# A four-layer transformer on one core: two rounds of cross scores in flight, and the fourth layer's batches overlapped

**Profiler page.** The page is one execution under the profiler, slowest core; times in us unless marked ns, Lnnn a source line. Parts: engine busy times, 40 slices in busy tenths (PEclk is TensorE's granted clock), DMA queues, the critical chain, the costliest instruction groups (busy, mean ns, idle before and its releaser), DMA issues. The chain is left out here.

```text
span 2233.5 us, 25582 instructions
## 1 busy us (share of the span) xinstructions
PE 1881.2 (84%) x9297; PEld 1137.7 (51%) x9297; DVE 1265.1 (57%) x3366; ACT 775.1 (35%) x1211; POOL 249.3 (11%) x395
## 2 busy tenths in 40 slices
PE   5367687778778789899999999999998869899988
PEld 5135465555534454454646454464645555555545
DVE  1047866976787847858585766768473521213122
ACT  0023333233234325545464544445454222212121
POOL 1012001111011002110111111020110010000000
PEclk9877798989989898999999999999999888999979
DMA  7654222204002104212130312414100010000000
GB/s 248 53 149 92 74 47 74 49 7 106 16 3 64 44 29 133 61 53 66 29 88 17 99 23 81 113 35 104 20 4 4 34 66 1 10 1 10 0 10 10
DMA packets 76277, 118.68 MB, mean 53 GB/s; under 512 B 15867, under 2 KB 35448, under 8 KB 75640
## 3 DMA queue, kind: packets, MB, share of 16 engines
q1 hardware_dynamic: 59073, 94.23, 17.2%
q10 hardware_dynamic: 17078, 22.82, 3.9%
HBM read 74.00 MB, written 39.87 MB: 51 GB/s over the span
## 5 line engine op out<-in xcount | busy, mean ns | idle before, releaser
L1413 ACT ACTIVATE probs<-bank 128x1024 f32<-128x1024 f32 x288 | 294.6, 1023 | 357.5 <-PE bank L1085 316.2
L1640 DVE TENSOR_REDUCE nm<-bank 128x2 f32<-128x1024 f32 x256 | 311.4, 1216 | 179.8 <-PE bank L1059 178.8
L1170 PE MATMUL bank<-hR_all,weights 128*128 128x256 f32 x1024 | 254.8, 398 | 36.5 <-DVE hid L1736 29.1
L1170 PEld LDWEIGHTS bank<-hR_all,weights 128*128 128x128 f32 x1024 | 193.6, 196 | 85.0 <-DVE hid L1736 39.9
L970 PE MATMUL bank<-weights,hid 128*128 128x256 f32 x832 | 190.8, 384 | 6.6 <-DVE xn L1807 4.4
L970 PEld LDWEIGHTS bank<-weights,hid 128*128 128x128 f32 x832 | 154.5, 190 | 36.5 <-issue 7.6
L1447 ACT ACTIVATE hid<-bank,vecs 128x256 f32<-128x256 f32 x192 | 84.0, 472 | 232.6 <-PE bank L1170 232.5
L1103 PE MATMUL bank<-probs,v_aug 128*32 128x512 f32 x1024 | 146.0, 644 | 21.5 <-ACT probs L1413 20.9
L1085 PE MATMUL bank<-q_stack,k_stack 64*128 64x512 f32 x512 | 130.4, 506 | 21.7 <-ACT probs L1413 16.6
L1807 DVE SCALAR_TENSOR_TENSOR xn<-bank,pr,xn 128x256 f32<-128x256 f32 x48 | 23.2, 484 | 195.9 <-PE bank L1312 195.1
L1059 PE MATMUL bank<-k_stack,q_stack 56*128 56x512 f32 x512 | 122.0, 472 | 14.4 <-DVE nm L1640 13.1
(11 more groups left out here) (236 smaller groups left out, 2943.5 us busy)
## 6 DMA issues: line engine op xcount, KB each, us to landing
q_stack<-q_scratch SPq DMA_DIRECT2D x96, 192.0 KB, 4.6
k_stack<-k_scratch SPq DMA_DIRECT2D x96, 192.0 KB, 5.0
q_scratch<-split SPq DMA_DIRECT2D x24, 512.0 KB, 2.7
k_scratch<-split SPq DMA_DIRECT2D x24, 512.0 KB, 2.9
q_scratch<-split SPq DMA_DIRECT2D x24, 256.0 KB, 3.0
k_scratch<-split SPq DMA_DIRECT2D x24, 256.0 KB, 3.2
gate_rows<-gate_scratch SPq DMA_DIRECT2D x28, 128.0 KB, 2.9
q_stack<-m_rows SPq DMA_DIRECT2D x96, 32.0 KB
```

The source lines that it names most:

```text
L1170: ins = mm(bank[:, R + h, e * HT:(e + 1) * HT], W[L]["m1"][:, k, m * P:(m + 1) * P], hR[h][:, k, :], start=(k == 0), stop=(k == KC - 1))
L1413: act(probs[:, 2 * pair:2 * pair + 2, :], bank[:, K:K + 2, :], ACT.Exp, scale=SCALE).then_inc(p_ok.sem, 1)
L1640: ins = V.tensor_reduce(nm[:, t, 4 * g + 2 * r:4 * g + 2 * r + 2], bank[:, S:S + 2, :], AX.X, ALU.max, negate=True)
```

**Timings so far.**

| what | value |
|---|---|
| median of three runs | 2256.65 us |
| the profiled execution: time, span | 2235.25 us, 2233.5 us |
| mean granted TensorE clock | 0.916 |
| busy: TensorE, VectorE, ScalarE, GpSimd | 84%, 57%, 35%, 11% |
| TensorE in 200 to 400, 800 to 1000, 1200 to 1400 us | 152.3, 182.1, 188.5 us busy; clock 0.83, 0.94, 0.97 |
| TensorE in 1700 to 1800, 2100 to 2233 us | 79.3, 117.4 us busy; clock 0.86, 0.89 |
| TensorE's transposes of probabilities (L1140), first 760 us | 21.5 us of waits for VectorE's masked probabilities (L1724) |
| fourth layer: per-batch keys and key-query products (L1244, L1250) | 4.1 and 4.4 us busy, 32 instructions each |
| fourth layer: hidden units (L1277, L1279) | 118.9 and 74.6 us busy |

**Computes.**

```python
# layers 1 to 3, per batch: self attention (16 heads of 16), cross attention, MLP, each residual
q, k, v = split(ln(x) * scale + shift @ w_qkv)        # layer 1: windows of 128, rolled by 64
x += gate * (softmax(q k^T / 4) v @ w_so + b)
s = (query(ln(x)) @ keys(ctx)^T) / 4                   # 512 x 64 for each of 16 heads
p = softmax(top_k(s, 16)) if layer == 1 else softmax(s)
x += p @ values(ctx) @ w_co + b
x += gate * mlp(ln(x))                                 # hidden 1024
# layer 4, per batch: a soft mixture of 3 experts
h = layer_norm(x) * gamma + beta
p = softmax((h @ Wq) (ctx @ Wk)^T / 16)                # 512 x 64
mix = concat(h, p @ (ctx @ Wv), anchor)                # 3 * 256 wide
pr = softmax(mix @ router_W + router_b)                # 512 x 3
e_i = silu(mix @ e_w1[i] + e_b1[i]) @ e_w2[i] + e_b2[i]   # hidden 512
g = sigmoid(silu(mix @ gate_w1 + gate_b1) @ gate_w2 + gate_b2)
x += g * ((sum_i pr[:, i] * e_i) @ out_w + out_b)
```

**Modification.** In layers 1 to 3 the scores of round n + 1 go into the PSUM bank as soon as round n has been read from it, before round n's probabilities are made: layer 1 gets two score buffers in turn and works on them in place, layers 2 and 3 get two probability buffers. The plan's durations are set anew, its slack goes from 0.05 to 0.2, and a table `HOLD` shifts the priority of more than 50 kinds of operation. In the fourth layer the keys, the key-query products and the value transposes are made once for all batches; they, the first batch's front and part of the folds enter the plan at layer 3's end. In the loop the front of batch b + 1 is laid between the units of batch b. The normalised rows, their transposes, the probabilities and the router weights have two buffers in turn. The probabilities of one batch of a pair have zeros beside them, so the folded product reads all 128 rows where it read 64. The second expert weights are loaded behind the late weights and have a semaphore of their own.

```diff
@@ Plan.add
+        layer = layer_of(args[0]) if args else 3
+        self.behind[key] = behind + HOLD.get((engine, stage, layer), 0.0)
-SLACK = 0.05
-BEHIND = [20.0, 0.0]
+HOLD = {
+    ("A", "ev_a", 0): 40, ("A", "ev_a", 1): -60, ("A", "ev_r", 1): -60, ("A", "ex", 1): -70, ("A", "exp", 2): -100,
...
+    ("PE", "keys_x", 2): 35, ("PE", "mT", 0): 205, ("PE", "mT", 1): 5, ("PE", "mT", 2): 20, ("PE", "out_s", 0): 35,
...
+}
+SLACK = 0.2
+BEHIND = [10.0, 60.0]
@@ make_plan
+        scores(0)
         for n in range(4):
...
+            if n < 3:
+                scores(n + 1)
+            probabilities(n)
+            transposed(n)
...
+    p.add("Z", "PE", "wq", (), 0.6, done)
+    p.add("Z", "V", "wq", (), 0.7, [("PE", "wq")])
+    p.add("Z", "PE", "kx_all", (), 1.9, [])
+    p.add("Z", "A", "kx_all", (), 0.6, [("PE", "kx_all"), ("V", "v", last, 1)])
+    p.add("Z", "PE", "vT", (), 1.9, [("A", "exp", last, steps - 1, 1)])
...
@@ tensor: scores and transposes
-                    wait(px_ok[h], i, n)
+                    wait(sx_sb[h] if L == 0 else sx_max[h], i, n)
+                    wait(px_ok[h], i, n - 1)
...
+                if n < 3:
+                    wait(sx_sb[h] if L == 0 else sx_max[h], i, n + 2)
+                else:
+                    wait(px_ok[h], i, n)
+                src = p_turn(L, h, n)
@@ tensor: the fourth layer, behind the plan
+            for m in range(4):
+                hidden(0, m)
+            pe.wait_ge(anc_ps, 1)
+            folded_values(1, 0, A)
+            folded_values(1, NX, A + 1)
+            pe.wait_ge(d_late[3], 16 * N_LATE[3])
+            wait3(rm_ok3, 0, 1)
+            folded_values(0, 1, O)
+            folded_values(0, 2, X)
+            for b in range(NB):
+                for m in range(4, 2 * RC):
+                    hidden(b, m)
+                if b == 0:
+                    pe.wait_ge(vW_ok, 4)
+                    folded_values(1, 1, A)
+                    folded_values(1, 2, A + 1)
+                if b + 1 < NB:
+                    for h in range(2):
+                        tr3(b + 1, h)
+                expert(b, 0)
+                for m in range(2 * RC, 3 * RC):
+                    hidden(b, m)
+                if b + 1 < NB:
+                    sx3(b + 1)
+                hidden(b, NX * RC)
+                hidden(b, NX * RC + 1)
+                expert(b, 1)
+                if b + 1 < NB:
+                    pT_3(b + 1)
+                    expert(b, 2)
+                    router3(b + 1)
+                    gate3(b)
+                    hidden(b + 1, 0)
+                    hidden(b + 1, 1)
+                    to_out(b)
+                    hidden(b + 1, 2)
+                    hidden(b + 1, 3)
+                else:
+                    gate3(b)
+                    expert(b, 2)
+                    to_out(b)
+                out3(b)
@@ scalar
+            for e in range(NX):
+                ac.dma_start(W[3]["w2"][:, e, :, :], kxn(a["L3_xcond_e_w2"][e])).then_inc(d_ew2, 16)
@@ vector: top 16, in place in one of two score buffers
-                            i = V.match_replace(rs[:, e, :], top[:, h, e, 0, :], sc[:, e, :], -LARGE)
+                        i = V.match_replace(sc[:, e, :], top[:, h, e, step // 2, :], sc[:, e, :], -LARGE)
@@ vector: the fourth layer
+            start_sum(0)
+            for b in range(NB):
+                more = b + 1 < NB
+                if more:
+                    for h in range(2):
+                        mom3(b + 1, h)
+                    for h in range(2):
+                        norm3(b + 1, h)
+                    now3(b + 1)
+                for h in range(2):
+                    add_expert(b, 0, h)
+                if more:
+                    max3(b + 1)
+                add_expert(b, 1, 0)
+                if more:
+                    pn3(b + 1)
+                add_expert(b, 1, 1)
+                if not more:
+                    gate3(b)
+                for h in range(2):
+                    add_expert(b, 2, h)
+                if more:
+                    lg3(b + 1)
+                    pr3(b + 1)
+                    gate3(b)
+                    start_sum(b + 1)
+                out3(b)
```

More of the change, by code:

```diff
@@ L258, in core @@
             for pair in range(2):
-                p.add("CK", "PE", "keys", (i, step, pair), 0.8 if L == 0 else 0.4,
+                p.add("CK", "PE", "keys", (i, step, pair), 0.65 if L == 0 else 0.4,
                       [("S", "mget", i, g) if c == 0 and pair == 0 else None,
@@ L285, in lane @@
         residual(0, ("PE", "out_s", i, h))
         norm(1)
-        p.add(ln, "PE", "query", (i, h), 1.75, [("A", "ev_r", i, 1, h)])
+        p.add(ln, "PE", "query", (i, h), 1.92, [("A", "ev_r", i, 1, h)])
         p.add(ln, "A", "q", (i, h), 0.75, [("PE", "query", i, h)])
-        for n in range(4):
[L290 to L304, removed]
@@ new lines, in lane, with scores @@
+        top = BEHIND[0] + BEHIND[1] * h
+        def scores(n):
+            free = [("A", "q", i, h), ("G", "kbd", i)] if n == 0 else [("A", "sc_ev", i, h, 0) if L == 0 else ("V", "smax", i, h, 0)] if n == 1 else [("A", "px", i, h, n - 2)]
+            p.add(ln, "PE", "scores", (i, h, n), 1.0 if L < 2 else 1.48, free + ([("A", "px", i, 0, 3)] if STAGGER and L == 0 and h and n == 0 else []))
+            if L == 0:
+                p.add(ln, "A", "sc_ev", (i, h, n), 0.5, [("PE", "scores", i, h, n), ("V", "top_mask", i, h, n - 2)])
+            else:
+                p.add(ln, "V", "smax", (i, h, n), 1.33, [("PE", "scores", i, h, n), ("PE", "pT", i, h, n - 2)])
@@ new lines, in probabilities @@
+        def probabilities(n):
+            if L == 0:
+                p.add(ln, "V", "top_max", (i, h, n), 1.82, [("A", "sc_ev", i, h, n), ("PE", "pT", i, h, n - 1)], behind=top)
+                for m in (1, 2, 3):
+                    p.add(ln, "V", "top_more", (i, h, n, m), 1.5, [], behind=top)
+            p.add(ln, "A", "ex", (i, h, n), 0.52, [("V", "top_max" if L == 0 else "smax", i, h, n)], table="exp")
+            if L == 0:
+                p.add(ln, "V", "top_mask", (i, h, n), 0.6, [("A", "ex", i, h, n)])
@@ L777, in anchors @@
                 sp.wait_ge(hd_ok.sem, hd_ok.end(2))
+                sp.wait_ge(v_ok.sem, v_ok.end(2))
+                sp.wait_ge(vx_ok.sem, vx_ok.end(2))
                 for e in range(NX):
@@ new lines, in of_contexts, with kx_all_4, vT_4 @@
+            def of_contexts(name, bk, done):
+                for m in range(KC):
+                    for k in range(KC):
+                        ins = mm(bank[:, bk, m * CS:(m + 1) * CS], w[name][:, k, m * P:(m + 1) * P], ctxT[:, 0, k, :], start=(k == 0), stop=(k == KC - 1))
+                ins.then_inc(done.sem, 1)
+            def kx_all_4():
+                of_contexts("k", A + 1, kx_ps3)
+            def vT_4():
+                pe.wait_ge(p_ok.sem, p_ok.end(2))
+                of_contexts("v", B, vT_ps3)
@@ new lines, in kq_all_4, with folded_values @@
+            def kq_all_4():
+                pe.wait_ge(wq_ok, 1)
+                wait3(kx_ok3, 0, 1)
+                for k in range(KC):
+                    for m in range(KC):
+                        ins = mm(bank[:, B + 1, k * CS:(k + 1) * CS], wqT[:, m, k * P:(k + 1) * P], kx_all[:, m, :], start=(m == 0), stop=(m == KC - 1))
+                ins.then_inc(kq_ps, 1)
+            def folded_values(pair, e, bk):
+                for k in range(KC):
+                    lhs = vT[:, k, pair * P:(pair + 1) * P]
+                    if e < NX:
+                        ins = mm(bank[:, bk, :], lhs, w[f"w1_{e}"][:, 2 + k, :], start=(k == 0), stop=(k == KC - 1))
+                    else:
+                        ins = mm(bank[:, bk, 0:C], lhs, w["g1"][:, 2 + k, :], start=(k == 0), stop=(k == KC - 1))
+                if e == NX:
+                    for k in range(KC):
+                        ins = mm(bank[:, bk, C:C + NX], vT[:, k, pair * P:(pair + 1) * P], w["r"][:, 2 + k, :], start=(k == 0), stop=(k == KC - 1))
+                ins.then_inc(vW_ps, 1)
@@ new lines, in fold, with tr3 @@
+            def fold(e):
+                wait3(vT_ok3, 0, 1)
+                if e == NX:
+                    pe.wait_ge(kq_ok, 1)
+                folded_values(0, e, B if e == 0 else B + 1)
+            def tr3(b, h):
+                wait3(xa_ok3, b, h + 1)
+                if b == 0:
+                    wait(vx_ok, NPH - 1, 1) if h == 0 else wait(o_ok, NPH - 1, NQ)
+                elif b == 1:
+                    wait3(rm_ok3, 0, 1)
+                    pe.wait_ge(vW_ok, 6)
+                else:
+                    wait3(gs_in3, b - 2, 2)
+                transposes(x_norm[:, 2 * h:2 * h + 2, :], X if h == 0 else O, aT_ps3)
@@ new lines, in sx3, with pT_3 @@
+            def sx3(b):
+                wait3(ha_ok3, b, 2)
+                pe.wait_ge(kq_ok, 1)
+                for t in range(NT):
+                    for k in range(KC):
```

(132 more changed lines are left out.)

566 lines of the change are left out of this document (246 added, 320 removed), and 11 rows, old and new, of the table HOLD.

**Outcome.** Change in run time: -7.8%.

The changed kernel takes 2081.01 us (median of 4 runs, 2074.61 to 2096.06) against 2259.55 us for the kernel before in the same comparison: a ratio of 0.9221, 95% interval 0.9167 to 0.9275. It is 178.5 us faster, more than twice the 80 us forecast, and outside the range.

A forecast was written before the change was run, and what follows sets the result against it. The prediction took TensorE to bound layer 4, running slowly and with gaps. About 60 us there, 15 in layer 1 and 5 in layers 2 and 3 summed to 80 us, giving 2177 us, range 2135 to 2215.

The forecast's parts named there:

- 60 and 20: Forecast gains: about 60 us in layer 4; 15 us in layer 1 plus 5 us in layers 2 and 3.
- 32 us of TensorE's waits gone: Layer 4: batch fronts beside the previous batch's experts, first front and folds in layer 3, remove 32 us of waits.
- the clock (15): Layer 4: holding a granted clock of 0.96 instead of about 0.92 over 388 busy us gives about 15 us.
- the shared keys (4.5): Layer 4: per-batch keys and key-query products, about 8.5 us, become one pass of under 4 us.
- the moved work (15): Layer 4: some 15 us of first-batch work slides into gaps of layer 3.
- eight folded products would take 4.5 us: Layer 4: eight products taking 7.19 us right behind a front would take 4.5 us, as the clock falls with gaps.
- the reordering of layers 2 and 3: Layers 2 and 3 run at about 94% TensorE, so reordering them gives about 5 us.
- My strongest way to a slower end: Layers 1 to 3: new static orders make in-order engines wait for each other, losing 70 us, ending at 2268 us.
- two rounds of scores in flight: Layer 1: cross scores in flight remove part of the 21.5 us wait for masked probabilities; counted as 15 us.

**Why the prediction had the direction right and the size wrong.**

The main cause of the measured outcome is layer 4, which went from 411.8 to 311.3 us, 100.5 of the 178.5 us. Layers 1 to 3 gave the other 78 us, mostly by the planner's new order. I had forecast 60 and 20. Two steps failed: my sum put the folded product's new width at nothing, where it gives 21 to 28 us, and it put the new order of layers 1 to 3 at 5 us, where it gives 59 us.

**Layer 4, the waits: right.** I counted 32 us of TensorE's waits gone (late weights 14.0 us, normalised rows about 9, transposes 5.8, small ones). The traces show 44.9 us of idle time before and 11.6 after, so 33.3 us. With the three later fronts put back behind the output product, layer 4 took 31.8 us more; waits for normalised rows were 16.6 us of it.

**Layer 4, the product width: a term that my sum lacked.** The rest of the gain is TensorE's busy time, 367.0 us before and 299.7 after (67.3 us); my terms for the clock (15), the shared keys (4.5) and the moved work (15) came to 34.5 us of it. What I left out is that each of 56 hidden units mixed four products over 128 rows with two over 64, and the change fills the missing rows with zeros. I read the diff's 128-row product as equal work. With 64 rows put back alone, the unit went from 2.57 to 2.97 us and layer 4 from 311.3 to 332.0 us. With 128 rows put into the kernel before alone, layer 4 fell from 411.8 to 383.8 us and the kernel from 2255.7 to 2220.8 us. So 21 to 28 of the 100.5 us are this one line. Of the 28 us at least 11 came by way of the clock: behind the router eight of these products took 7.19 us at a granted clock of 0.50 with 64 rows, and 5.40 us at 0.68 with 128. The rest is the switch itself, and that could have been seen before: TensorE's weight loads (PEld) stood idle for 0.76 us at each switch and for 0.24 us within a kind, with no wait on any semaphore.

Weight loads of TensorE in the kernel before, at full clock:

```profile
2012.77 0.19 PEld L1277 LDWEIGHTS bank<-hT,weights 128*128 128x128 f32 x1 [0.24 <-issue]
2013.20 0.19 PEld L1277 LDWEIGHTS bank<-hT,weights 128*128 128x128 f32 x1 [0.24 <-issue]
2014.15 0.29 PEld L1279 LDWEIGHTS bank<-p_tm_all,weights 64*128 64x128 f32 x2 [0.76 <-issue]
2015.20 2.89 PEld L1312 LDWEIGHTS bank<-weights,probs 128*128 128x128 f32 x14 [0.76 <-issue]
```

Each switch of height delays the next load by about half a microsecond, and of that 0.2 us shows in the time (0.39 us for the two switches of a unit). The Trainium skill, "TensorE: Matmul & The Clock Gate" ("Why this matters for your kernels"), says that a single product of 32 rows takes the same time as one of 128. No run here has 32 rows. Products of 64 rows among themselves agree with it: eight in a row took 7.19 us at a clock of 0.50, twice the 3.60 us of eight products of 128 rows at full clock. Between products of 128 rows the measurement differs, by 0.2 us for each switch.

**Layer 4, the clock: too small, and the cause in the main wrong.** I reckoned with 388 busy us going from 0.92 to 0.96, 15 us. The traces show 367.0 busy us at 0.90 and a clock of 0.97 after, which by the same reckoning is about 26 us, an estimate that holds the 11 us named above. I said that the clock falls with the gaps. The mean was 0.97 after the change and 0.93 with the fronts behind the output again, which fits. So does this: in the kernel before, right behind a wait of 4.5 us for normalised rows, 16 products took 3.64 us that take 2.0 us in other batches. But the longest fall comes right behind the router, whose products have three columns, and it is there with and without gaps. Windows of the kernel before over the router and the 7.2 us behind it:

```profile
1958.00:1963.40 5.40, 5.40 (x34) 4.78 (x32) 0.00 (x0) 0.00 (x0) 0.00 (x0) 0.93 0.01 3
1963.40:1970.60 7.20, 7.20 (x10) 2.56 (x10) 5.51 (x18) 3.56 (x5) 0.00 (x0) 0.50 0.00 0
```

and of the kernel after:

```profile
1854.60:1860.00 5.40, 4.83 (x33) 4.62 (x31) 1.43 (x5) 0.00 (x0) 0.00 (x0) 0.81 0.00 0
1860.20:1866.00 5.80, 5.80 (x17) 4.75 (x18) 1.21 (x4) 1.37 (x2) 0.00 (x0) 0.60 0.00 0
```

Before the change TensorE had been busy without a break from 1950.0 to 1963.4 us when the clock fell to 0.50, the lower level of 1.2 GHz. After it, the 16 products behind the router took 5.97, 5.53 and 5.14 us instead of 3.62. So the forecast that eight folded products would take 4.5 us in place of 7.19 once no gap stood before them missed what slowed them. With 128 rows they took 5.40, 5.40 and 5.37 us even with the later fronts, and their gaps, back behind the output product. That the router causes the fall, and why it is smaller with 128 rows, was not tried.

**Layers 1 to 3, the order: the largest miss.** I gave 5 us to the reordering of layers 2 and 3, nothing to that of layer 1, and feared the plan's new numbers. They are three: the slack (by how much later than the earliest an operation may start and still be chosen for its priority), the offsets of the two lanes, and the table of holds, which shifts priorities. With the old slack, the old offsets and no holds the changed kernel took 2139.7 us, 59 us more than with the new ones. The slack alone brought back 37 us of it (2102.6 us), slack and offsets together 44 (2095.2 us), and the table of holds the last 14. The intervals of the last three kernels overlap (0.9265 to 0.9349, 0.9255 to 0.9319, 0.9167 to 0.9275), so the shares of offsets and table are not settled, while the gain with the slack alone is clear of the old order (0.9438 to 0.9517). TensorE's idle time repeats better than the times (250.4, 248.7 and 249.0 us in three kernels with the same order) and divides the gain otherwise. From the traces, for layers 1 to 3:

| kernel | layers 1 to 3 | TensorE idle | granted clock |
|---|---|---|---|
| before the change | 1821.7 us | 307.5 us | 0.92 |
| the change, old order, one round in flight | 1859.1 us | 315.2 us | 0.91 |
| the change, old order | 1828.1 us | 299.8 us | 0.92 |
| with the new slack | 1788.3 us | 281.9 us | 0.93 |
| with the new slack and offsets | 1781.5 us | 266.2 us | 0.93 |
| the whole change | 1783.0 us | 250.4 us | 0.93 |

By idle time, slack, offsets and table give 18, 16 and 16 us. The rest of the slack's 37 us shows as shorter busy time, at a slightly higher clock; whether the order brings that about or it is scatter is not shown.

My error was to count only waits that the diff's code names. By the traces, the order decides how much of the next phase fills the gaps of layer 1: TensorE did 512 us of work from 200 to 820 us with it, 482 without, both at a clock of 0.90. My strongest way to a slower end, in-order engines blocking each other by the new order, was the reverse of what happened. Which waits the slack shortens stays open; no single group of waits explains its 18 us.

**Layers 1 to 3, two rounds of scores in flight: about right.** I gave 15 us. With the old slack, offsets and no holds, one round in place of two took 2160.4 instead of 2139.7 us, 21 us. Between those two kernels TensorE's wait for masked probabilities in layer 1 went from 38.0 to 27.9 us, and its idle time in layers 1 to 3 fell by 15.4 us.

**What is left over.** Of layer 4's 100.5 us, the rows give 21 to 28 and the overlap 32. The remaining 41 to 48 us, by the traces, are the 14.0 us wait for weights, 12.9 us of products that left this stretch (8.5 of keys and key-query, 3.8 of values, 0.6 of transposed weights), and the first batch's front with its waits and the slow products behind its router. No run took these apart. The products that left stand in layers 1 to 3 now, whose 78 us are net of them.

**What to carry to other kernels.**

When products of different heights alternate on TensorE, look at the idle time before the weight loads: if it is larger at the switch and no semaphore is named, fill the short operand with zeros to full height. When the engines follow a planned static order, vary the planner's own parameters first: letting it choose by the path behind an operation among all that could start within 0.2 us instead of 0.05 was one number and came with 37 us here, of which 18 us show as less idle time of TensorE. And lay a serial front beside the previous iteration's work, counting the slower products behind it (12 us here) with its waits (19 us).

**What was unexpected of the hardware.**

- A pair of 64-row products between 128-row products costs 0.39 us more per unit of six products than a pair of 128-row products with half the rows zero (2.97 against 2.57 to 2.58 us), at full clock.
- Right behind the router's 32 products of three columns the granted clock fell to 0.50 over 7.2 us, though TensorE's record shows no idle time in them or in the 8 us before. With 128 rows in place of 64 in the products that follow, it was 0.68 over 5.4 us.
- Layers 1 to 3, with one and the same order of instructions, ended at 1761.5, 1768.9 and 1783.0 us in three kernels, while layer 4 repeated within 0.3 us. A difference of 20 us in the first part, read from two single traces, would have meant little. TensorE's idle time in it was 248.7, 249.0 and 250.4 us, so that is the number to compare.
